# Four scan inflows and the experts' bias on GpSimd, half of a widening on ScalarE, and a new set of fills

**Trace summary.** The page is one execution under the profiler, slowest core; times in us unless marked ns, Lnnn a source line. Parts: engine busy times, 40 slices in busy tenths (PEclk is TensorE's granted clock), DMA queues, the critical chain, the costliest instruction groups (busy, mean ns, idle before and its releaser), DMA issues.

```text
span 154.3 us, 3688 instructions; the slowest of 8 cores (153.3 to 154.3 us)
## 1 busy us (share of the span) xinstructions
PE 144.4 (94%) x1412; PEld 119.5 (77%) x1412; DVE 107.5 (70%) x290; ACT 81.6 (53%) x230; POOL 53.8 (35%) x78
## 2 busy tenths in 40 slices
PE   6998799999998999999989999978999999999992
PEld 2574768876874889989878699766579788999992
DVE  1389999996999985479647946666856574375651
ACT  3398899569859752616532382561354236084200
POOL 6300659903976752235811525515100100100000
PEclk9999999999999999999999999999999999999999
DMA  6798999999810000000000000000000000000001
GB/s 93 194 173 258 346 345 345 300 364 320 342 56 2 0 0 0 4 4 0 0 6 0 0 4 0 2 0 4 0 0 4 0 0 4 2 0 0 4 0 34
DMA packets 2371, 12.40 MB, mean 80 GB/s; under 512 B 425, under 2 KB 1074, under 8 KB 1842
## 3 DMA queue, kind: packets, MB, share of 16 engines
q1 hardware_dynamic: 2192, 12.11, 25.8%
q10 hardware_dynamic: 162, 0.07, 0.2%
HBM read 12.04 MB, written 0.13 MB: 79 GB/s over the span
## 4 chain that ended last, share of the span: by engine, by line
PE 74%; DVE 10%; DMA 8%; issue 3%; SPq 2%; ACT 1%; POOL 0%; DVEq 0%
PE ps L530 69%; DMA pack_keys<-in_keys 8%; PE ps L720 3%; DVE row_max L1334 2%; DVE scores L1338 2%; PE ps L544 1%; SPq L504 1%; ACT scores L962 1%; DVE swept L1194 1%; DVE row_sum L1275 1%; DVE V L1256 1%; DVE x_res L1419 1%; DVE scores L1270 0%; DVE row_max L1266 0%; PE ps L798 0%
## 5 line engine op out<-in xcount | busy, mean ns | idle before, releaser
L530 PE MATMUL ps<-xT,pack_moe 128*128 128x128 f32 x256 | 34.5, 279 | 0.0
L530 PEld LDWEIGHTS ps<-xT,pack_moe 128*128 128x128 f32 x256 | 31.0, 192 | 2.3 <-issue 2.1
L1078 POOL TENSOR_TENSOR swept<-swept,c_copy 128x512 f32<-128x512 f32 x14 | 18.1, 1299 | 14.9 <-DVE swept L1194 14.2
L906 ACT ACTIVATE decay<-late,pack_mamba 128x126 f32<-128x126 f32 x64 | 19.8, 394 | 1.9 <-DVE late L1237 1.6
L1045 POOL TENSOR_TENSOR rstd<-mean_var,half 128x1 f32<-128x1 f32 x12 | 6.6, 550 | 39.7 <-DVE mean_var L1155 39.7
L1194 DVE TENSOR_TENSOR_SCAN swept<-decay,ps 128x512 f32<-128x512 f32 x16 | 19.5, 1217 | 0.9
L1419 DVE SCALAR_TENSOR_TENSOR x_res<-ps,gate,x_res 128x128 f32<-128x128 f32 x32 | 11.1, 345 | 10.5 <-PE ps L530 10.3
L530 PE MATMUL ps<-pack_moe,swept 128*128 128x128 f32 x96 | 13.6, 278 | 0.8 <-DVE x_res L1419 0.8
L530 PE MATMUL ps<-pack_moe,pack_front 128*128 128x128 f32 x96 | 14.0, 282 | 0.4 <-DVE x_res L1419 0.3
L530 PE MATMUL ps<-warm 128*128 128x512 bf16 x42 | 13.2, 439 | 1.2 <-DVE warm L1429 1.2
L530 PE MATMUL ps<-swept,ident 128*128 128x256 f32 x54 | 14.1, 387 | 0.0
(11 more groups left out here) (171 smaller groups left out, 274.2 us busy)
## 6 DMA issues: line engine op xcount, KB each, us to landing
pack_moe<-in_moe SPq DMA_DIRECT2D x1, 4120.0 KB
pack_moe<-in_moe SPq DMA_DIRECT2D x1, 3076.0 KB, 24.7
pack_attn<-in_attn SPq DMA_DIRECT2D x1, 1088.0 KB, 15.8
pack_keys<-in_keys SPq DMA_DIRECT2D x1, 1024.0 KB, 12.2
pack_attn<-in_attn SPq DMA_DIRECT2D x1, 514.0 KB, 25.7
pack_attnx<-in_attnx SPq DMA_DIRECT2D x1, 385.0 KB, 16.9
pack_shape<-in_shape SPq DMA_DIRECT2D x1, 326.0 KB, 13.1
pack_front<-in_w_in SPq DMA_DIRECT2D x1, 260.0 KB, 4.8
```

Of the source, the lines that this page charges most:

```text
L530: return pe.matmul(out_ap, lhsT, rhs, start=start, stop=stop)
L906: ins = act.activation(later(decay[:, s % RING, i, c, :]), later(delta[:, c, cols(t)]), ACT.Exp, scale=a_neg[:, c, n:n + 1])
L1078: pool.tensor_tensor(weighed[:, s % RING], state[:, s % RING], c_rows, ALU.mult).then_inc(hc_done[t], 1)
```

**Old kernel.**

| | before |
|---|---|
| median of 3 runs | 156.2 us (156.1 to 156.25) |
| the profiled execution's own time | 156.05 us |
| its span (slowest core; cores 153.3 to 154.3) | 154.3 us |
| PE busy | 144.4 us (94%) |
| DVE busy | 107.5 us (70%) |
| ACT busy | 81.6 us (53%) |
| POOL busy | 53.8 us (35%) |
| chain that ended last: PE, DVE, DMA | 74%, 10%, 8% |

**Computes.**

```python
# Mamba, per position: 16 states n for each of 256 channels
h = exp(d_t * a) * h + d_t * b_t * u_t        # the inflow is (d_t u_t) b_t
y_t = einsum('bds,bs->bd', h, c_t)
# second mixture of experts (8 experts, 2 chosen)
gate = softmax(where(top2, logits, -inf))
hid = relu(einsum('td,edh->teh', xt, W1) + b1)
out = einsum('ted,te->td', einsum('teh,ehd->ted', hid, W2) + b2, gate)
```

**Change tried.** Step 5 of the first stream's scan and steps 3, 5 and 7 of the second's have their inflow formed by GpSimd, from rows of B that ScalarE copies to SBUF, into the slot of the ring of states in which the scan then runs. The second mixture's bias is a product of b_2, now loaded to all partitions, with the gates, and three halving sums, all on GpSimd; the transposes, the matmul, the copy of the gates and the ring slot for them go. Half of the widening of the first self-attention keys moves from VectorE to ScalarE (two instructions). The fills behind the start are 16 in place of 32. The copies' and products' places in the order are new, and the lists of turns with them; three signals of the projections become one count.

```diff
+DRAWN = ((5,), (3, 5, 7))
 ...
-GATE_SLOT = 4
-
-
-def bank_slot(m, e):
-    return e + 1 if m == 1 and e >= GATE_SLOT else e
+BIAS_AT = 5
 ...
-        if m == 1 and i == GATE_SLOT - 1:
-            steps.append(("gate_turn", t))
         if i >= 2:
             steps.append(("down", t, m, i - 2))
-        if m == 1 and i == GATE_SLOT - 1:
+        if m == 1 and i == 1:
+            steps.append(("bias_of", t))
+        if m == 1 and i == BIAS_AT + 1:
             steps.append(("expert_bias", t))
         if m == 0 and 1 < i <= E:
             steps.append(("act", t, m, i - 1))
 ...
+        if s + 2 in DRAWN[t]:
+            steps.append(("copy_b", t, s + 2))
 ...
-        if t == 1 or s < AHEAD_FROM:
-            steps.append(("inflow", t, s))
-        if t == 0 and s == AHEAD_FROM:
-            steps.append(("inflow", t, s))
+        ahead = [s] if t == 1 or s <= AHEAD_FROM else []
         if t == 0 and AHEAD_FROM <= s < STEPS - 1:
-            steps.append(("inflow", t, s + 1))
-        steps += [("scan", t, s), ("weigh", t, s)]
+            ahead.append(s + 1)
+        steps += [("inflow", t, n) for n in ahead if n not in DRAWN[t]]
+        steps.append(("scan", t, s))
+        if s + 2 in DRAWN[t]:
+            steps.append(("draw", t, s + 2))
+        steps.append(("weigh", t, s))
         if t == 0 and s == RING:
             steps.append(("fold", t))
 ...
-    ("out1", 0, 1): 1,
-    ("probs", 0, 0, 0): 11,
-    ("queries0", 0, 0): 1,
-    ("scores0", 0, 0): 1,
-    ("turn_out", 0, 2): 1,
-    ("up", 0, 1, 0): 2,
-    ("keys0", 1, 0): 10,
-    ("out1", 1, 1): 1,
-    ("out1", 1, 2): 1,
-    ("up", 1, 0, 0): 2,
-    ("values1", 1, 2, 0): 1,
+    ("probs", 0, 0, 0): 5,
+    ("keys0", 1, 0): 11,
 ...
-WARM_BANK = {
-    ("lift",): 2, ("gate_y",): 2, ("norm", 1): 0, ("norm", 2): 3, ("norm", 3): 1, ("norm", 4): 1, ("norm", 5): 1, ("queries0", 0): 2, ("scores0", 0): 0,
-    ("probs", 0, 0): 2, ("probs", 0, 1): 3, ("values0", 0): 0, ("up", 0, 0): 0, ("up", 1, 0): 0, ("project1",): 0,
-    ("scores1", 1, 0): 1, ("scores1", 1, 1): 2, ("values1", 1, 0): 2, ("values1", 1, 1): 3,
-    ("values1", 2, 0): 2, ("values1", 2, 1): 3, ("turn_out", 1): 3, ("turn_out", 2): 3, ("out1", 1): 0, ("out1", 2): 0, ("queries_x",): 0,
-}
 ...
-        b_2 = sb("b_2", [E, D])
+        b_2 = sb("b_2", [P, E, D])
 ...
+        b_copy = sb("b_copy", [P, 2, PAIR, P])
 ...
-        gateT = sb("gateT", [E, T])
-        gated = sb("gated", [P, NP, RING, C0 * P])
+        biases = c_copy.rearrange("p k r t -> p (k r) t")
+        gated = state.rearrange("p r i c t -> p (r i c t)").rearrange("p (k r f) -> p k r f", k=NP, r=RING)
 ...
-            sp.dma_start(b_2[:], a["b_2"]).then_inc(loaded["moe1"], 16)
+            sp.dma_start(b_2[:].rearrange("p e d -> p (e d)"), a["b_2"].partition_broadcast(P)).then_inc(loaded["moe1"], 16)
 ...
-                    pe.wait_ge(bu_done[t], STEPS)
+                    pe.wait_ge(bu_done[t], formed_by(t, STEPS))
+                    pe.wait_ge(b_copied[t], drawn_by(t, STEPS))
 ...
-            def gate_turn(t):
-                slot_free(t, 1, GATE_SLOT)
-                pe.wait_ge(gate_w[t], 2)
-                pe.transpose(at(t, GATE_SLOT % RING, P)[0:E], gate[:, t, :], ident).then_inc(b2_done[t], 1)
-
-            def expert_bias(t):
-                pe.wait_ge(loaded["moe1"], 32)
-                pe.wait_ge(gateT_ready[t], 1)
-                mm(at(t, GATE_SLOT % RING)[:, P:2 * P], gateT[:, cols(t)], b_2[:]).then_inc(b2_done[t], 1)
 ...
+            def copy_b(t, s):
+                i = drawn_by(t, s)
+                act.wait_ge(b_spread[t], s // 2 + 1)
+                if i >= 2:
+                    act.wait_ge(drawn[t], i - 1)
+                elif t == 1 and DRAWN[0]:
+                    act.wait_ge(drawn[0], len(DRAWN[0]))
+                act.copy(b_copy[:, i % 2].rearrange("p i t -> p (i t)"), at(t, 3)[:, s % 2 * PAIR * P:(s % 2 + 1) * PAIR * P]).then_inc(b_copied[t], 1)
+
 ...
+            def widen(t):
+                act.wait_ge(k1_turned[t], 1)
+                keys = kT1[0][:].rearrange("p (b j) -> p b j", b=GB)[:, 2 * t:2 * t + 2]
+                for h in range(HQ // 2, HQ):
+                    ins = act.mul(Kx[0][:, 2 * t:2 * t + 2, h], keys, kc[:, K_HEAD + h:K_HEAD + h + 1])
+                ins.then_inc(k1_wider[t], 1)
+
 ...
+            def draw(t, s):
+
+                i = drawn_by(t, s)
+                pool.wait_ge(b_copied[t], i + 1)
+                pool.wait_ge(bu_done[t], 1)
+                pool.wait_ge(hc_done[t], weighed_by(t, s - RING))
+                pool.tensor_tensor(state[:, s % RING], du[:, :, cols(t)].unsqueeze(1).to_broadcast([P, PAIR, NC, P]),
+                                   b_copy[:, i % 2].unsqueeze(2).to_broadcast([P, PAIR, NC, P]), ALU.mult).then_inc(drawn[t], 1)
 
 ...
+            def bias_of(t):
+
+                if t == 0:
+                    pool.wait_ge(hc_done[1], weighed_by(1, STEPS - 1))
+                    pool.wait_ge(last_weighed[1], 1)
+                else:
+                    pool.wait_ge(acc_done[0], E + BIAS_AT + 1)
+                pool.wait_ge(loaded["moe1"], 32)
+                pool.wait_ge(gate_w[t], 2)
+                pool.tensor_tensor(biases[:], b_2[:], gate[:, t, :].unsqueeze(2).to_broadcast([P, E, D]), ALU.mult).then_inc(b2_done[t], 1)
+                for i, n in enumerate((4, 2, 1)):
+                    pool.wait_ge(b2_done[t], i + 1)
+                    pool.tensor_tensor(biases[:, 0:n], biases[:, 0:n], biases[:, n:2 * n], ALU.add).then_inc(b2_done[t], 1)
+
 ...
+                if s in DRAWN[t]:
+                    dve.wait_ge(drawn[t], drawn_by(t, s + 1))
+                    inflows = state[:, s % RING].rearrange("p i c t -> p (i c t)")
+                else:
+                    dve.wait_ge(bu_done[t], formed_by(t, s + 1))
+                    inflows = bank(inflow_bank(t, s))
                 dve.wait_ge(decay_ready[t], s + 1)
                 dve.tensor_tensor_scan(state[:, s % RING].rearrange("p i c t -> p (i c t)"), decay[:, s % RING].rearrange("p i c t -> p (i c t)"),
-                                       bank(inflow_bank(t, s)), 0.0, ALU.mult, ALU.add).then_inc(scan_done[t], 1)
 ...
-                dve.tensor_tensor(Kx[0][:, 2 * t:2 * t + 2], keys, heads, ALU.mult).then_inc(k1_wide[t], 1)
+                dve.wait_ge(k1_turned[t], 1)
+                heads = kc[:, K_HEAD:K_HEAD + HQ // 2].unsqueeze(1).unsqueeze(3).to_broadcast([P, 2, HQ // 2, S])
+                keys = kT1[0][:].rearrange("p (b j) -> p b j", b=GB)[:, 2 * t:2 * t + 2].unsqueeze(2).to_broadcast([P, 2, HQ // 2, S])
+                dve.tensor_tensor(Kx[0][:, 2 * t:2 * t + 2, 0:HQ // 2], keys, heads, ALU.mult).then_inc(k1_wide[t], 1)
 
             def values_1(t):
-                dve.wait_ge(v1_done[t], 1)
 ...
             def expert_bias(t):
-                dve.wait_ge(b2_done[t], 2)
-
-                dve.wait_ge(acc_done[t], E + GATE_SLOT - 2)
-                dve.tensor_tensor(x_res[:, t, :], x_res[:, t, :], at(t, GATE_SLOT % RING)[:, P:2 * P], ALU.add).then_inc(b2_added[t], 1)
+                dve.wait_ge(b2_done[t], 4)
+                dve.wait_ge(acc_done[t], E + BIAS_AT)
+                mark(dve.tensor_tensor(x_res[:, t, :], x_res[:, t, :], biases[:, 0], ALU.add), "expert_bias", t)
 
             def down(t, m, e):
 ...
-                if m == 1 and e == GATE_SLOT - 2:
-                    dve.wait_ge(b2_added[t], 1)
+                if m == 1 and e == BIAS_AT:
+                    after("expert_bias", t)
```

More of the change, by code:

```diff
@@ L220 @@
     "tensor": (
[4 rows of a table removed]
[4 rows of a table added]
     "scalar": (
[3 rows of a table removed]
[3 rows of a table added]
     "gpsimd": (
-        10, 2, 1, 2, 1, 1, 1, 3, 1, 1, 1, 1, 5, 1, 2, 1, 2, 3, 2, 3, 2, 6, 1, 1, 1, 2, 3, 7,
-        1, 2, 1, 1, 3),
+        10, 1, 1, 2, 1, 3, 2, 5, 1, 1, 6, 2, 4, 4, 2, 3, 1, 3, 1, 3, 3, 2, 1, 2, 1, 1, 2, 3,
+        1, 3, 2, 2, 1, 1),
     "vector": (
[4 rows of a table removed]
[4 rows of a table added]
 }
 WARM = {
-    ("out1", 0, 1): 1,
-    ("probs", 0, 0, 0): 11,
-    ("queries0", 0, 0): 1,
-    ("scores0", 0, 0): 1,
-    ("turn_out", 0, 2): 1,
-    ("up", 0, 1, 0): 2,
-    ("keys0", 1, 0): 10,
-    ("out1", 1, 1): 1,
-    ("out1", 1, 2): 1,
-    ("up", 1, 0, 0): 2,
-    ("values1", 1, 2, 0): 1,
+    ("probs", 0, 0, 0): 5,
+    ("keys0", 1, 0): 11,
 }
@@ L257 @@
 WARM_COLUMNS = 512
-WARM_BANK = {
-    ("lift",): 2, ("gate_y",): 2, ("norm", 1): 0, ("norm", 2): 3, ("norm", 3): 1, ("norm", 4): 1, ("norm", 5): 1, ("queries0", 0): 2, ("scores0", 0): 0,
[3 rows of a table removed]
-}
+WARM_BANK = {("probs", 0, 0): 2}
 WARM_EARLY = {("keys0", 1, 0): 7, ("keys0", 1, 1): 7, ("context", 1, 0): 7, ("spread", 0, 1): 7, ("spread", 0, 2): 7, ("spread", 0, 3): 7}
@@ L416, in build @@
             "b_spread c_spread c_copied decay_ready bu_done scan_done hc_done y_added")
+        b_copied, drawn = by_stream("b_copied drawn")
```

(57 more changed lines are left out.)

11 lines of the change are left out of this document (4 added, 7 removed), and 22 rows, old and new, of the table TURNS.

**Forecast.** VectorE's chain, nearly matched by GpSimd's, was taken to bound the second scan, and TensorE the end behind the scans. 156.2 - 0.3 - 0.9 - 0.6 = 154.4 us, taken as 154.6 for new waits; range 153.2 to 156.4.

**After the run.** The kernel now needs 1.6% more time.

The changed kernel took 158.74 us (median of 4 runs, 158.44 to 159.4) against 156.22 us of the kernel before in the same comparison: a ratio of 1.0158, with a 95% interval of 1.011 to 1.0205. It is 2.5 us slower.

What follows compares the result with a forecast made beforehand.

Steps and rivals of the forecast that it cites:

- GpSimd has room; I book 0.3 us gained in the second scan: Second stream's scan: GpSimd takes most of 3.9 us of products, VectorE sheds 2.1 us, yet only 0.3 us is gained.
- The sentence for the other side: Second scan: GpSimd's three extra serial products delay states and scores by up to 2 us, ending at 156.8 us; slower 0.14.
- Six fewer fills before the first probabilities: nothing: Before the first probabilities: dropping six fills gains nothing, since VectorE bounds that stretch.
- The gain behind the scans, 0.9 + 0.6 = 1.5 us: Behind the scans, on TensorE: ten fewer fills give 0.9 us, removed gate turns and bias matmul perhaps 0.6 us.
- The bias takes GpSimd about 5 us per stream, on an engine nearly free: Second mixture's bias: one product and three sums cost GpSimd about 5 us per stream, where it is nearly free.
- ScalarE gains four copies and has the room: In the scans: ScalarE takes on four copies and has room for them; no time was booked.

**Why the prediction was wrong.**

154.6 us were predicted with a range of 153.2 to 156.4; 158.74 us were measured against 156.22 before, slower and not faster.

The main cause: four scans got a second SBUF operand and were started while GpSimd was reading SBUF. The scan of VectorE reads the decay from SBUF and read the inflow from PSUM; with the inflow formed by GpSimd in the scan's own slot, both come from SBUF. The four then took 2.23 us each on the slowest core in place of 1.21 (on the cores whose clock did not fall the last took 1.58), as each waited for the instruction that GpSimd had in hand. With the products and their waits kept on GpSimd but the scans reading PSUM (an older inflow, so the drawn one is left out), the kernel took 155.66 us, 0.27% below the kernel before, where the change is 1.58% above it: 2.9 us hang on that operand. Some 2.4 us of them also stand between the cores that kept the full clock in both kernels; the rest is TensorE's clock, which fell on two to four cores of each execution of the changed kernel and on none with the scans on PSUM. With GpSimd held still, such a scan took 1.23 us, so it is not slow by itself.

- **"GpSimd has room; I book 0.3 us gained in the second scan" failed, and it is the step that decided.** Its prices were right (1.27 us a product, 0.69 us a saved inflow), but it moved an operand without asking what the scan would then read. VectorE's account is 4 x (1.01 - 0.69) = 1.3 us worse before any wait behind it, and GpSimd's sums that met a scan took 1.52 us for 0.73. At the first experts the slowest core was 3.8 us behind, a core of full clock 2.8.
- **The sentence for the other side (GpSimd's products, one after another, hold the scans up by 2 us, 156.8 us) had the sign and the place, but not the mechanism.** With all products on GpSimd and only the operand's place changed the loss was gone. Yet the products did cost something: with them the scans' stretch, from the first of the four scans to the first experts' input, was 34.5 us with the operand in PSUM and 33.5 before. Counted from the same point, the second stream's first scan came 1.3 us later, 0.5 of it in the new order even without the products, and a cast of VectorE ahead of it that ran beside GpSimd's delayed weighings took 1.19 us for 0.22; this is read from the traces, and no run prices it alone. The sum itself was slightly off as well: 154.6 and 2 us make 156.6, not 156.8.
- **"Six fewer fills before the first probabilities: nothing" failed.** TensorE waits there for the softmax of the first stream, but where the clock falls it goes on at half of it afterwards. With the four inflows back on VectorE and the scans in the old order, five fills gave 156.25 us and eleven 154.99: 1.25 us. In the changed kernel core 3 had a granted clock of 0.84, 0.50 and 0.80 between 48 and 54 us and was 1.0 us behind core 4, which had 1.00, and the other six cores fall into the same two groups. ScalarE's last decay, which stands behind the probabilities in its order, came later on core 3, and the last scan then met a second weighing (2.29 us for 1.58). That this 1.0 us is the clock's is read from the eight cores and was not tested by itself. The kernel with the scans on PSUM kept 1.00 with five fills, so five can be enough or not, by how TensorE's waits fall; which of the waits decides was not tested. Core 3's windows (busy of PE, PEld, DVE, ACT, POOL, then the clock):
```profile
48.00:50.00 2.00, 1.30 (x11) 0.85 (x12) 2.00 (x7) 2.00 (x7) 1.92 (x3) 0.84 0.03 8
50.00:52.00 2.00, 2.00 (x7) 1.05 (x6) 2.00 (x4) 1.29 (x5) 1.79 (x3) 0.50 0.00 0
52.00:54.00 2.00, 2.00 (x49) 1.67 (x51) 1.98 (x1) 1.17 (x2) 1.92 (x2) 0.80 0.00 0
```

- **The gain behind the scans, 0.9 + 0.6 = 1.5 us, came out as 1.1 us.** The lag of 3.8 us at the first experts is 2.7 at the last addition: from one to the other it is 93.2 us before and 92.1 to 92.2 with the change. And with the four inflows on VectorE, the old order of the scans and eleven fills the kernel is at 0.9932 of the kernel before, 1.1 us below. The split between the fills (nine, not ten, went behind the second scan), the bias and the new order there was not measured.
- **"The bias takes GpSimd about 5 us per stream, on an engine nearly free" held:** 1.90 us for the product (2.6 were expected) and 2.60 for the three sums, with no wait for it on the chain.
- **"ScalarE gains four copies and has the room" held:** about 0.37 us each, and ScalarE is busy 53% of the span as before.

What stays open: how much of its time the changed kernel would get back with eleven fills and GpSimd's inflows kept (not run), and how the 0.7 us between 155.66 (GpSimd's products, scans on PSUM) and 154.99 us (no products, old order, eleven fills) divides between products and order; the clock was at 1.00 in both.

**What to carry to other kernels.**

Before a product is moved to another engine, look at where its output will lie for the instruction that reads it: an operand moved from PSUM to SBUF can give a VectorE instruction two SBUF inputs, and then the price is about the rest of whatever GpSimd has in hand at its start, here 1.0 us on a scan of 1.21 us. The overlap decides, not the load: the same scans with an inflow of 0.69 us by VectorE itself ahead of them took 1.36 us. And fills ahead of a wait are not free to drop because TensorE waits there: here six of them were worth 1.25 us by the clock behind the wait. So read the granted clock of the windows after it, on every core. Last, a list of turns belongs to the waits it was made for: with the four inflows back on VectorE and the new order kept the kernel was at 161.83 us, with the old order at 156.25.

**What the runs showed of the hardware.**

- A VectorE scan over 128x512 fp32 takes 1.21 us with one operand in PSUM and 1.23 us with both in SBUF when GpSimd is still. When GpSimd reads SBUF at its start, it ends 1.07 to 1.11 us after GpSimd's instruction does, whatever was left of that (nine scans in three kernels, on the slowest core of each; GpSimd's rest from 0.1 to 1.2 us).
- GpSimd's instruction that comes while such a scan runs waits as well: a sum of 0.73 us took 1.52 and 1.53, and a cast of 0.40 us took 1.32.
- A VectorE cast of 32x128 from fp32 to bf16 took 0.22 us, and 1.19 us beside a run of GpSimd weighings that ended 0.08 us before it, in the changed kernel; 1.19 us too with the scans on PSUM.
- TensorE was busy 0.84 and 1.17 of 2 us in two windows, and its granted clock read 0.70 and 0.50 in the two behind them; with six more fills of 512 columns in that place (1.95 and 1.30 of 2 us busy) it stayed at 1.00. With 0.90 and 1.18 of 2 us in the kernel with the scans on PSUM it stayed at 1.00 as well, so these shares alone do not tell when it falls.
